# A low-rank product of two output tiles as two matmuls of 64 contraction rows on the two row halves of TensorE's array

## The diff under test

`times_a` and the tail put tile 0 of a pair on array rows 0 to 63 and tile 1 on rows 64 to 127, each a matmul of 64 contraction rows with a tile position. So each half needs all four combinations of parts: 16 rows each of A high and A low against t high and t low. `aT` is loaded in 512-byte pieces, so that the upper half of the partitions holds the even tiles and the lower half the odd ones; `a_raw` and `a_parts` are half as wide. The split of t and of A is one multiply-add on VectorE over all 128 partitions, with 0 or -1 of each row as the factor (`row_minus`, made once at the start), in place of two subtractions of 32 partitions for t and one of 64 partitions for A. The tail has one copy and one multiply-add for A where it had two of each. `sel` has 0.5 in place of 0.25.

```diff
             def load_a(b, who, prev):
...
-                    sp.dma_start(a_raw[r * RANK:(r + 1) * RANK, :],
-                                 aT[bass.ds(who, 1), :, :].rearrange("a r n -> r (a n)")).then_inc(a_loaded, 16)
+                    sp.dma_start(a_raw[r * RANK:(r + 1) * RANK, :].rearrange("r (p n) -> r p n", n=P),
+                                 aT[bass.ds(who, 1), :, :].rearrange("a r (p t n) -> r t (a p) n", t=2, n=P)
+                                 [:, r * RANK // HALF, :, :]).then_inc(a_loaded, 16)
...
-                    copy(a_parts[u][:, :], a_raw[:, bass.ds(p * 2 * P, 2 * P)]).then_inc(a_hi_ready, 1)
+                    copy(a_parts[u][:, :], a_raw[:, bass.ds(p * P, P)]).then_inc(a_hi_ready, 1)
...
+            def take_hi(out, hi, rows, raw):
+
+                return nc.vector.scalar_tensor_tensor(out, hi, row_minus[:, rows:rows + 1], raw,
+                                                      mybir.AluOpType.mult, ADD)
...
-                for q in (1, 3):
-                    rows = slice(32 * q, 32 * q + 32)
-                    last = sub(t_parts[rows, :], tsum[rows, :], t_parts[rows, :])
-                last.then_inc(t_ready, 1)
+                take_hi(t_parts[:, :], t_parts[:, :], 0, tsum[:, :]).then_inc(t_ready, 1)
...
-                sub(a_parts[u][HALF:P, :], a_raw[HALF:P, bass.ds(p * 2 * P, 2 * P)],
-                    a_parts[u][HALF:P, :]).then_inc(a_ready, 1)
+                take_hi(a_parts[u][:, :], a_parts[u][:, :], 1, a_raw[:, bass.ds(p * P, P)]).then_inc(a_ready, 1)
...
+            def by_half(bank, a, cols, t):
+
+                rows = slice(t * HALF, (t + 1) * HALF)
+                return nc.tensor.matmul(bank[:, :], a[rows, cols], t_parts[rows, :], start=True, stop=True,
+                                        tile_position=(t * HALF, 0))
...
                 for t in range(2):
-                    last = nc.tensor.matmul(ta[t][:, :], a_parts[u][:, t * P:(t + 1) * P], t_parts[:, :],
-                                            start=True, stop=True)
+                    last = by_half(ta[t], a_parts[u], slice(0, P), t)
                 last.then_inc(ta_done, 1)
...
-                nc.tensor.matmul(tail_banks[tile % len(tail_banks)][:, :], tail_a(tile), t_parts[:, :],
-                                 start=True, stop=True).then_inc(tail_ta_done, 1)
+                by_half(tail_banks[tile % len(tail_banks)], w_hi[0], slice(tile // 2 * P, (tile // 2 + 1) * P),
+                        tile % 2).then_inc(tail_ta_done, 1)
```

More of the change, by code:

```diff
@@ L66, in low_rank_chain @@
         b_twice = sb("b_twice", 2 * CHUNKS * RANK, f32)
-        a_raw = sb("a_raw", FEAT, f32)
-        a_parts = [sb(f"a_parts{i}", 2 * P, f32r) for i in range(2)]
+        a_raw = sb("a_raw", FEAT // 2, f32)
+        a_parts = [sb(f"a_parts{i}", P, f32r) for i in range(2)]
+        row_at, row_bits, row_minus = sb("row_at", 2, mybir.dt.int32), sb("row_bits", 2, mybir.dt.int32), sb("row_minus", 2, f32)
         t_parts = sb("t_parts", TOKENS, f32r)
@@ L85, in low_rank_chain @@
         sel_placed, sel_marked, sel_ready = sem("sel_placed"), sem("sel_marked"), sem("sel_ready")
+        minus_ready = sem("minus_ready")
         a_hi_ready, a_ready = sem("a_hi_ready"), sem("a_ready")
@@ L106, in piece @@
             return c, kk, slice(k * TOKENS, (k + 1) * TOKENS), slice(kk * 2 * P, (kk + 1) * 2 * P)
-        def tail_a(tile):
-            return w_hi[tile // 8][:, (tile % 8) * P:(tile % 8 + 1) * P]
         tail_banks = [ta[0], ta[1], wx[0][0], wx[0][1], wx[1][0], wx[1][1]]
@@ L305, in _ @@
             act.wait_ge(a_loaded, BATCH * (16 * P // RANK))
-            for h in range(2):
-                act.wait_ge(blocks_done, S * BLOCKS - BLOCKS + h + 1)
-                copy(w_hi[h][:, :], a_raw[:, h * BLOCK_COLS:(h + 1) * BLOCK_COLS]).then_inc(a_hi_ready, 1)
+            act.wait_ge(blocks_done, S * BLOCKS - BLOCKS + 1)
+            copy(w_hi[0][:, :], a_raw[:, :]).then_inc(a_hi_ready, 1)
             repeat_b(BATCH)
@@ L333, in _ @@
             nc.gpsimd.iota(sel_at[:, :], pattern=[[1, P]], base=P, channel_multiplier=-1).then_inc(sel_placed, 1)
+            nc.gpsimd.iota(row_at[:, :], pattern=[[0, 2]], base=0, channel_multiplier=1).then_inc(sel_placed, 1)
             for k in range(CHUNKS):
@@ L433, in row @@
                     step(b, PAIRS - 2 + u, u, prev, more)
-            dve.wait_ge(sel_placed, 1)
+            dve.wait_ge(sel_placed, 2)
             nc.vector.tensor_scalar(sel_on[:, :], sel_at[:, :], RANK - 1, None,
@@ L438, in _ @@
             dve.wait_ge(sel_marked, 1)
-            nc.vector.tensor_scalar(sel[:, :], sel_on[:, :], 0.0, 0.25, mybir.AluOpType.is_equal,
+            nc.vector.tensor_scalar(sel[:, :], sel_on[:, :], 0.0, 0.5, mybir.AluOpType.is_equal,
                                     mybir.AluOpType.mult).then_inc(sel_ready, 1)
+            for n, bit in enumerate((RANK, 2 * RANK)):
+                nc.vector.tensor_scalar(row_bits[:, n:n + 1], row_at[:, n:n + 1], bit, None,
+                                        mybir.AluOpType.bitwise_and).then_inc(sel_marked, 1)
+            dve.wait_ge(sel_marked, 3)
+            nc.vector.tensor_scalar(row_minus[:, :], row_bits[:, :], 0.0, -1.0, mybir.AluOpType.is_gt,
+                                    mybir.AluOpType.mult).then_inc(minus_ready, 1)
+            dve.wait_ge(minus_ready, 1)
             for k in range(CHUNKS):
@@ L450, in _ @@
             S = BATCH * PAIRS
[L451 to L454, removed]
+            dve.wait_ge(a_hi_ready, S - PAIRS + 1)
+            take_hi(w_hi[0][:, :], w_hi[0][:, :], 1, a_raw[:, :]).then_inc(a_ready, 1)
             finish_y(S, TILES - 2, 0)
@@ L544, in _ @@
             sum_groups(BATCH)
-            pe.wait_ge(a_ready, S - PAIRS + 2)
+            pe.wait_ge(a_ready, S - PAIRS + 1)
             pe.wait_ge(out_ready, (S - PAIRS) * 2)
```

## The program it belongs to

```python
# x (8, 512, 2048) f32; ids (8,), weight (8, 2048, 2048), A (8, 2048, 16), B (8, 16, 2048)
w = weight[ids]
x = x + einsum('bsi,boi->bso', x, w)            # the large product
Bx = einsum('bni,bri->bnr', x, B[ids])          # rank 16
x = x + einsum('bnr,bor->bno', Bx, A[ids])      # out, scaling 1.0
```

## Baseline

| what | value |
| --- | --- |
| time, median of 3 | 1486.52 us (1485.59 to 1486.64) |
| time of the profiled execution | 1485.81 us |
| its span | 1484.0 us |
| TensorE busy in the span | 1462.6 us (99%) |
| VectorE, ScalarE, GpSimd busy | 43%, 25%, 11% |
| chain that ended last | PE 97%, of it `wx` 93%, `bx` 2%, `ta` 2% |
| `ta` matmuls in the stream (L495) | 112, record of one 389 ns |
| granted TensorE clock, mean | 0.996 of full speed |

### One profiled run, no edit

The page is one execution under the profiler, slowest core; times in us unless marked ns, Lnnn a source line. Parts: engine busy times, 40 slices in busy tenths (PEclk is TensorE's granted clock), DMA queues, the critical chain, the costliest instruction groups (busy, mean ns, idle before and its releaser), DMA issues.

```text
span 1484.0 us, 18204 instructions
## 1 busy us (share of the span) xinstructions
PE 1462.6 (99%) x6544; PEld 1189.7 (80%) x6544; DVE 635.0 (43%) x647; ACT 369.6 (25%) x400; POOL 156.0 (11%) x122
## 2 busy tenths in 40 slices
PE   7999999999999999999999999999999999999996
PEld 6888878888788887888778887888878888788884
DVE  6222434336343363443633445434454334543344
ACT  5122321223221242122322123212241221421211
POOL 0000001101011011011110110101101101011012
PEclk9999999999999999999999999999999999999998
DMA  8222643337333383333723338333373334633334
GB/s 281 99 90 98 220 124 119 122 113 232 127 126 121 109 260 107 124 116 115 271 99 113 127 113 258 113 113 113 133 238 116 124 113 145 225 115 123 108 88 138
DMA packets 57359, 210.97 MB, mean 142 GB/s; under 512 B 7168, under 2 KB 10240, under 8 KB 52736
## 3 DMA queue, kind: packets, MB, share of 16 engines
q1 hardware_dynamic: 57344, 210.79, 41.5%
HBM read 177.21 MB, written 33.55 MB: 142 GB/s over the span
## 4 chain that ended last, share of the span: by engine, by line
PE 97%; DVE 1%; ACT 1%; POOL 0%; SPq 0%; DMA 0%; issue 0%; POOLq 0%
PE wx L527 93%; PE bx L477 2%; PE ta L495 2%; DVE w_lo L347 1%; ACT w_hi L227 1%; PE tsum L486 0%; POOL y L342 0%; DVE g_lo L347 0%; DMA w_raw<-wT 0%; SPq L134 0%; DVE t_parts L347 0%; POOLq L47 0%; PE ta L554 0%; DVE x_lo L347 0%; ACT x_hi L227 0%
## 5 line engine op out<-in xcount | busy, mean ns | idle before, releaser
L527 PE MATMUL wx<-x_hi,w_hi 128*128 128x512 f32 x2048 | 798.4, 390 | 7.8 <-DVE w_lo L347 7.8
L527 PE MATMUL wx<-x_lo,w_hi 128*128 128x512 f32 x2048 | 797.4, 389 | 0.0
L527 PE MATMUL wx<-x_hi,w_lo 128*128 128x512 f32 x2048 | 797.2, 389 | 0.0
L347 DVE TENSOR_TENSOR w_lo<-w_raw,w_hi 128x1024 fp32r<-128x1024 f32 (+1 forms) x268 | 357.5, 1334 | 551.8 <-ACT w_hi L227 551.8
L227 ACT ACTIVATE w_hi<-w_raw 128x1024 fp32r<-128x1024 f32 (+1 forms) x268 | 273.9, 1022 | 1052.3 <-PE wx L527 1052.0
L527 PEld LDWEIGHTS wx<-x_hi,w_hi 128*128 128x128 f32 x2048 | 384.8, 188 | 93.4 <-issue 13.7
L527 PEld LDWEIGHTS wx<-x_hi,w_lo 128*128 128x128 f32 x2048 | 384.8, 188 | 80.2
L527 PEld LDWEIGHTS wx<-x_lo,w_hi 128*128 128x128 f32 x2048 | 384.9, 188 | 79.6
L321 POOL TENSOR_TENSOR y<-x_hi,x_lo (+1 forms) x112 | 149.2, 1355 | 1308.9 <-DVE out_sb L387 1308.9
L364 DVE TENSOR_TENSOR y<-wx,y 128x512 f32 (+1 forms) x128 | 82.7, 686 | 130.0 <-PE wx L527 130.0
L387 DVE TENSOR_TENSOR out_sb<-ta,y 128x512 f32<-128x512 f32 x112 | 72.1, 686 | 119.1 <-PE ta L495 119.1
(11 more groups left out here) (26 smaller groups left out, 67.5 us busy)
## 6 DMA issues: line engine op xcount, KB each, us to landing
w_raw<-wT SPq DMA_DIRECT2D x252, 512.0 KB, 3.2
x_raw<-xT SPq DMA_DIRECT2D x28, 1024.0 KB, 7.0
outT<-out_sb SPq DMA_DIRECT2D x56, 512.0 KB, 2.6
a_raw<-aT SPq DMA_DIRECT2D x64, 128.0 KB, 6.5
y<-xT SPq DMA_DIRECT2D x16, 256.0 KB, 4.2
outT<-y SPq DMA_DIRECT2D x8, 512.0 KB, 3.8
w_raw<-wT SPq DMA_DIRECT2D x16, 128.0 KB, 4.7
b_raw<-bT SPq DMA_DIRECT2D x8, 128.0 KB, 3.4
```

Of the source, the lines that this page charges most:

```text
L347: return nc.vector.tensor_tensor(out, a, b, SUB)
L527: last = nc.tensor.matmul(wx[u][t][:, :], w[c][:, own], x[:, cols], start=k == 0 and n == 0, stop=k == CHUNKS - 1 and n == 2)
```

## A guess before measuring

The prediction took TensorE's gapless matmuls as the bound. It added +6.4 us for 56 pairs in the stream and -1.1 us for the tail, giving +5.3 us, 1491.8 us, with a range of 1475 to 1501 us.

## Measured

Change in run time: +0.74%.

| | before | after |
| --- | --- | --- |
| time, median of 4 runs | 1486.58 us | 1497.47 us |
| ratio, 95% interval | | 1.0074 (1.0056 to 1.0091) |
| span of the profiled execution | 1484.0 us | 1494.8 us |
| TensorE busy | 1462.6 us | 1473.1 us |
| VectorE busy | 635.0 us | 607.0 us |

The change makes the kernel 10.9 us slower, although VectorE and ScalarE (369.6 to 362.3 us) have less to do and the DMA moves fewer bytes (210.97 to 206.78 MB).

The account below looks back on a forecast made before the run.

Parts of the forecast that it names:

- What bounds it: Whole kernel: TensorE bounds it, matmuls without a gap, 0.225 us each; the split and load of A lie off the path.
- Both halves at once: The 56 `ta` pairs in the stream: both halves run together, 0.225 us a pair instead of 0.45 us, saving 12.6 us.
- A price per passage: Around each `ta` pair: partition changes lose about 0.34 us, as around `bx`; 0.115 us more a pair, +6.4 us over 56.
- The tail: After the stream: one multiply-add for two subtractions saves about 0.7 us, overlap of the first two matmuls perhaps 0.4 us.
- The sum: Whole kernel: +6.4 us in the stream less 1.1 us in the tail gives +5.3 us, 1491.8 us.
- The side of the forecast: Whole kernel: slower, with chance 0.62, against same 0.11 and faster 0.27.
- The strongest way to the other side: `ta` pairs: half weights load under the running matmul, no drain; 12.6 and 1.1 us saved, 1472.8 us; chance of faster 0.27.

## Review

### Why the prediction was right on the side and short on the size

**The main cause.** The kernel became 10.9 us slower because each of 56 pairs of half matmuls sits alone between full matmuls, and each passage (from the whole array to row halves and back) costs 0.44 us, more than the 0.227 us that running two matmuls at once saves. With only the two half matmuls put into the kernel of before it took 1497.87 us instead of 1486.27 us; with full matmuls put back into the changed kernel it took 1486.86 us.

**What bounds it: right.** The prediction took TensorE as the bound, with matmuls of 0.225 us one behind the other, and the load and splits of A as off the path. TensorE is busy for 99% of the span before and after, and with full matmuls back and the new load and splits kept, nearly all of the loss was gone.

**Both halves at once: right.** It expected the halves to run side by side, as four column groups do in `bx`, and to save 0.225 us a pair. They start 0.003 us apart, and one half in a passage takes as long as two (in the mean 1.085 us each from the full matmul ahead to the second behind). This agrees with the Trainium skill, "TensorE: Matmul & The Clock Gate", part 3 on packing small matmuls, which has matmuls on different row groups start about 4 ns apart.

**A price per passage: right, but too small.** The prediction took 0.34 us for a passage from the one around the `bx` matmuls, which use four groups of 32 columns, so +0.115 us a pair and +6.4 us in the stream. Measured are +0.210 us a pair and 11.8 us. This is the step that was mis-sized, in two parts:

- Through the second full matmul behind, a passage loses 1.085 - 3 x 0.2267 = 0.405 us. The records show it in four places: the pair starts 0.09 us late; its own weights are loaded in the open (with two pairs in a passage, the second starts 0.337 us after the first, 0.11 us more than a matmul's pace); the full matmul behind starts another 0.09 us late; and the one behind that 0.11 us, which fits the load of the first one's weights, as it too starts only with its matmul. `bx` has 32 columns of weights, the pair has 128. When the pair was cut to 32 columns the passage lost 1.007 - 0.680 = 0.327 us, close to the 0.34 us of `bx`. So the passage was priced by one with a shorter load of weights.
- Behind the pair some ten matmuls start up to 0.236 us apart instead of 0.227 us, 0.032 us in all. The prediction had no term for this, though the trace of the kernel before has it around `bx` too: the third to sixth full matmul behind it start 0.228 to 0.236 us apart, 0.02 us in all.

The Trainium skill, "TensorEngine Tiling (Array Packing)", section "Tiling Modes", states that a change of tiling mode drains TensorE. The runs agree in so far as the loss goes with the number of changes; how much of it is a drain they do not show. One half in each of 112 passages took 1533.69 us, 36.2 us more than two halves in each of 56; two pairs in each of 56 passages took 1509.8 us, only 12.3 us more than one pair, which is one matmul's time for each.

**The tail: right in size, in part by luck.** About -1.1 us were expected, 0.7 us from one multiply-add instead of two subtractions and 0.4 us from the overlap of the first two matmuls with A. From the start of the last `bx` to the end of the span the tail takes 21.34 us instead of 22.50 us, -1.16 us. The multiply-add saved 0.63 us. The first two matmuls saved 0.69 us, but they ran at a granted clock of 0.50 before and of 1.00 after, which the prediction did not have. Of these 1.32 us, 0.95 us reached the first store. How much of the 0.69 us the overlap alone is worth is not shown.

**The sum.** +6.4 - 1.1 = +5.3 us was forecast; 11.96 us in the stream, its start with it, less 1.16 us in the tail is +10.8 us in the span, and +10.9 us was measured. The side of the forecast held; the size was about half. The strongest way to the other side, weights of a half loaded under the running full matmul, did not happen: in the trace the pair's weights start to load only with the pair, after 0.35 us of idle time of the loads.

### What to carry to other kernels

Half-array matmuls save a matmul's time for each pair but cost a price for each passage between partitions of the array, here 0.44 us with the slow starts behind against a saving of 0.227 us: put several pairs into one passage or leave the array whole. With two pairs in a passage, the stretch to the twelfth matmul behind took 3.607 us, against an estimated 3.627 us for four full matmuls (3.173 us plus two at 0.227 us), so that is about the break-even here; more than two pairs in a passage were not run. When a price is taken from another place of the same trace, compare the shape of the weights too, and measure from a matmul well ahead to one well behind, as the row of the matmul itself can get shorter while its neighbours lose.

### What was not expected of the hardware

- After a passage the matmuls do not return to their pace at once: for up to some ten of them the starts are up to 0.236 us apart, then 0.227 us again. The kernel of before with only the halves put in shows it as well, and so does the kernel before itself behind `bx`; what causes it stays open.
- With full matmuls on the half-wide `a_parts` the pair's second matmul and the four behind it are slower too, by 0.033 us in all, without a change of partition. Loading the same weights twice in the kernel of before does not do it; the cause stays open.
